# Layer 2 attention: value products of two groups back to back, a cycle later, and the output a cycle later

## What was changed

The value products of groups 2 and 3 of the batch before run back to back in cycle 1, those of groups 0 and 1 in cycle 3 of their own batch; cycles 0 and 2 have none. The turned probabilities keep four groups instead of two. VectorE divides o in cycle 1 instead of cycle 0. The output product moves from cycle 1, position 1, to cycle 2, position 3, in the place of a "rest", and a "rest" takes its old place.

```diff
     2: [[[], [], [("k", 0)], [("xT",), ("rest",)]],
-        [[], [("out",)], [("q", 0)], [("rest",)]],
-        [[], [("k", 1)], [("v", 0, 0), ("rest",)], []],
+        [[], [("rest",)], [("q", 0)], [("rest",)]],
+        [[], [("k", 1)], [("v", 0, 0)], [("out",)]],
         [[], [("v", 1, 0)], [("v", 2, 0)], [("rt",)]]],
...
-        pT = sb("pT", [KT, 2, GH * KC, S])
+        KEPT = 4 if layer == 2 else 2
+        pT = sb("pT", [KT, KEPT, GH * KC, S])
...
         def behind(t, par, i):
+            if layer == 2:
+                if i == 1:
+                    return [(t - 1, 1 - par, 2), (t - 1, 1 - par, 3)] if exists(t - 1) else []
+                return [(t, par, 0), (t, par, 1)] if i == 3 and exists(t) else []
...
-                                               v[:, par, t, head(i, a), :], pT[:, i % 2, KC * a + t, :],
+                                               v[:, par, t, head(i, a), :], pT[:, i % KEPT, KC * a + t, :],
...
-                        if i == 0 and divided and exists(t - 1):
+                        if i == (1 if layer == 2 else 0) and divided and exists(t - 1):
                             divide_o(t - 1)
```

More of the change, by code:

```diff
@@ L1223, in copy_turn @@
                     act.wait_ge(s_turned.sem, s_turned.at(b, TURNS * i + k))
-                    act.activation(pT[:, i % 2, 4 * k:4 * (k + 1), :], full_ps[0:KT, bank_of["turn", i, k], 0:4 * S]
+                    act.activation(pT[:, i % KEPT, 4 * k:4 * (k + 1), :], full_ps[0:KT, bank_of["turn", i, k], 0:4 * S]
                                    .rearrange("p (j s) -> p j s", j=4), ACT.Copy).then_inc(s_pTc[0].sem, 1)
@@ L1517, in copy_turn @@
                     dve.wait_ge(s_turned.sem, s_turned.at(b, TURNS * i + k))
-                    dve.tensor_copy(pT[:, i % 2, 4 * k:4 * (k + 1), :], full_ps[0:KT, bank_at(("turn", i, k), b), 0:4 * S]
+                    dve.tensor_copy(pT[:, i % KEPT, 4 * k:4 * (k + 1), :], full_ps[0:KT, bank_at(("turn", i, k), b), 0:4 * S]
                                     .rearrange("p (j s) -> p j s", j=4)).then_inc(s_pTc[1].sem, 1)
```

## The program it belongs to

```
q = x @ Wq.T + bq ; k = ctx @ Wk.T + bk ; v = ctx @ Wv.T + bv
q = q * cos + rotate_half(q) * sin ; k = k * cos + rotate_half(k) * sin
scores = einsum('bqhd,bkhd->bhqk', q, k) / sqrt(16)
probs = softmax(scores) ; o = einsum('bhqk,bkhd->bqhd', probs, v)
x = x + tanh(g_xattn[2]) * (o @ Wo.T + bo)
```

## The kernel as it stood

| what | value |
|---|---|
| median of 3 runs | 2721.7 us (2721.25 to 2722.13) |
| profiled execution | 2722.32 us, span 2720.5 us |
| TensorE busy, whole span | 2594.7 us (95%) |
| 1300 to 1620 us (layer 2 attention): TensorE, VectorE, ScalarE, GpSimd busy | 309.21, 253.54, 225.87, 143.29 us of 320 |
| granted clock there | 1.00 |
| scores began in cycles 3, 0, 1, 2 and 3 again | 1442.68, 1447.69, 1452.22, 1457.54, 1462.87 us |
| last turn of cycle 2 began | 1462.28 us |

### Profiler output for the unedited kernel

One profiled execution on the slowest core, in us unless ns is written; L12 is line 12 of the kernel. 1 busy time (PEld: TensorE's weight loads), 2 busy tenths in 40 slices (PEclk: granted clock), 3 DMA queues, 4 the chain that ended last, 5 costly groups with the idle time before them and its releaser, 6 DMA issues. The chain is left out here.

```text
span 2720.5 us, 56728 instructions
## 1 busy us (share of the span) xinstructions
PE 2594.7 (95%) x19818; PEld 1975.0 (73%) x19818; DVE 1541.3 (57%) x4177; ACT 1306.4 (48%) x3622; POOL 615.9 (23%) x614
## 2 busy tenths in 40 slices
PE   6999989999999999889999998999998999989998
PEld 4777766666666666656677767999996777768887
DVE  4787875555555555536788874233235787842222
ACT  4777763434343434331677763333335777732222
POOL 0666630000000000000544431222221111013332
PEclk8999999999999999999999999999999999999999
DMA  4000003000000000010000007999992000069996
GB/s 125 19 19 18 13 1 118 8 13 7 13 7 14 11 10 7 1 35 1 21 19 24 19 7 263 330 332 323 325 331 50 25 19 24 7 227 304 312 308 223
DMA packets 91811, 267.57 MB, mean 98 GB/s; under 512 B 25068, under 2 KB 50804, under 8 KB 77268
## 3 DMA queue, kind: packets, MB, share of 16 engines
q1 hardware_dynamic: 74356, 242.53, 25.7%
q0 software_dynamic: 13632, 18.62, 3.2%
q10 hardware_dynamic: 3616, 3.67, 0.4%
HBM read 248.13 MB, written 16.65 MB: 97 GB/s over the span
## 5 line engine op out<-in xcount | busy, mean ns | idle before, releaser
L1051 PEld LDWEIGHTS a_full_ps<-ident,a_probs 112*125 112x125 f32 x2688 | 367.8, 190 | 140.9 <-issue 72.7
L2158 PEld LDWEIGHTS m_banks<-m_x_inT,m_w 128*128 128x128 f32 x3824 | 435.1, 192 | 15.2 <-issue 13.5
L2158 PE MATMUL m_banks<-m_x_inT,m_w 128*128 128x128 f32 x3824 | 442.2, 276 | 1.4 <-ACT m_x_inT L2229 0.9
L1217 ACT ACTIVATE a_probs<-a_masked,a_negmax 112x375 f32<-112x375 f32 x512 | 305.9, 599 | 272.0 <-DVE a_negmax L1492 271.9
L1051 PE MATMUL a_full_ps<-ident,a_probs 112*125 112x112 f32 x2688 | 412.7, 280 | 17.7 <-DVE a_pT L1518 9.7
L1518 DVE COPY a_pT<-a_full_ps 125x448 f32<-125x448 f32 x448 | 276.4, 621 | 215.1 <-PE a_full_ps L1051 209.9
L948 PE MATMUL a_full_ps<-attention_room 128*125 128x256 f32 (+1 forms) x960 | 334.4, 475 | 8.7 <-ACT a_qT L1207 2.7
L940 PE MATMUL a_full_ps<-attention_room 128*128 128x375 f32 x896 | 321.4, 487 | 11.4 <-PEq L2001 8.6
L1492 DVE CUSTOM_DVE_ANT_0 a_masked<-a_sc_ps,a_mask_add 112x375 f32<-112x375 f32 x512 | 249.9, 544 | 26.6 <-PE a_sc_ps L1038 25.2
L1217 ACT ACTIVATE a_probs<-a_sc_ps,a_negmax 112x375 f32<-112x375 f32 x384 | 216.9, 576 | 85.2 <-DVE a_negmax L1498 85.0
L1038 PE MATMUL a_sc_ps<-a_kT,a_qT 32*112 32x375 f32 (+1 forms) x1792 | 241.9, 514 | 4.9 <-ACT a_probs L1217 3.6
(11 more groups left out here) (260 smaller groups left out, 3423.6 us busy)
## 6 DMA issues: line engine op xcount, KB each, us to landing
m_w<-in_L2f_w SPq DMA_DIRECT2D x105, 1024.0 KB, 6.5
m_w<-in_L3f_w SPq DMA_DIRECT2D x72, 768.0 KB, 4.8
attention_room<-in_ctxT SPq DMA_DIRECT2D x64, 375.0 KB, 3.1
m_w<-in_L3f_w SPq DMA_DIRECT2D x36, 640.0 KB, 5.7
m_b<-in_L2f_b SPq DMA_DIRECT2D x35, 128.0 KB, 8.0
p_rows<-normed SPq DMA_DIRECT2D x16, 224.0 KB, 6.3
attention_room<-in_L0x_spline_wT SPq DMA_DIRECT2D x1, 2048.0 KB, 10.3
net_room<-in_L1f_w SPq DMA_DIRECT2D x2, 1024.0 KB
```

The costliest lines, as they stand in the source:

```text
L1051: mm = pe.transpose(full_ps[0:KT, bank_at(("turn", i, k), b), (j % 4) * S:(j % 4 + 1) * S], probs[:, i % 2, a, t * KT:(t + 1) * KT], ident ...
L1217: act.activation(probs[:, i % 2, a, 0:SK], src, ACT.Exp, bias=negmax[:, m:m + 1], scale=-1.0 if mask else 1.0, accum_out=rowsum[:, par, n: ...
L2158: mm = pe.matmul(ab_ps[:, (par * FC + f) % RING, i * SLOTS:(i + 1) * SLOTS], w[:, par, c, f * P:(f + 1) * P], x_inT[:, c, :], start=(c == ...
```

## A guess before measuring

TensorE was taken as almost gapless, with cycles floored by ScalarE and VectorE. Cycles 4.3 + 4.9 + 6.25 + 5.6 = 21.05 us, 0.86 more a batch, times 15 is 12.9 slower: 2734 us, range 2724 to 2740.

## On the chip

The kernel now needs 0.67% more time.

The changed kernel takes 2740.57 us (median of 4 runs, 2739.47 to 2743.83) against 2721.91 us before. The ratio is 1.0067, with a 95% interval from 1.0052 to 1.0082: 18.7 us slower by the medians. The profiled execution took 2743.83 us with a span of 2742.0 us; its granted clock was 0.985, before 0.984.

A forecast was written before the change was run, and what follows sets the result against it.

The forecast's parts named there:

- the mechanism of cycle 2: Layer 2, cycle 2: the third turn waits for ScalarE's key copy, starts at about 4.9 us, then turn 0.47, output 0.86.
- four terms: Predicted lengths of layer 2's cycles 0, 1, 2 and 3: 4.3, 4.9, 6.25 and 5.6 us, together 21.05 a batch.
- The gains: Layer 2: two pairs save 0.26 us and the division wait of 0.47 goes; 0.73 us a batch, 11.7 over 16.
- Cycle 0 was put at 4.3 us: Layer 2, cycle 0: loses its 0.71 us product but falls only from 4.53, as the next scores need the exponentials.
- Cycle 1 was put at 4.9: Layer 2, cycle 1: 0.58 us more product, 0.86 and 0.47 less, plus a short query product wait.
- The short wait of the query product: Layer 2, cycle 1: the query product waits briefly for a bank; no separate size was given.
- the forecast's other terms: Layer 2, cycle 1, from 5.32 us: product adds 0.58, output takes away 0.86, division wait takes away 0.47.
- Cycle 2 was put at 6.25: Layer 2, cycle 2: about 6.25 us with the output behind the third turn, 0.9 more than before.
- Cycle 3 was put at 5.6: Layer 2, cycle 3: grows by 0.58 us to 5.6 with the added value product.
- the forecast's own 0.86 us: Layer 2, whole batch: predicted growth from 20.19 to 21.05 us.
- The other side: Layer 2: early key copy and exponentials let cycles without products shrink fully; 11.7 us gained, 2710 us; chance of faster 0.07.

## Looking back

### Why the prediction was right in direction and too small in size

**The main cause.** The change takes work of TensorE out of cycles that cannot get shorter, because a use there waits until VectorE or ScalarE has copied its PSUM bank out, and puts it where it adds its full length. The product taken out of cycle 0 gave back 0.01 us, since VectorE's copies hold that cycle; the one taken into cycle 3 cost 0.53. The output stands at the end of cycle 2, behind a turn that waits for ScalarE's copy of the keys: that cycle became 1.05 us longer, though a product had left it, and cycle 1, which the output left and a product entered, only 0.29 us shorter. That is 1.28 us more for each batch and 18.49 us over the stage, of 18.7 in all. Each part loses alone: with only the pairs the batch took 21.11 us, with only the output moved 20.92, against 20.18 before.

**Forecast slower, 2734 us; measured 2740.57.** The direction held, and so did the mechanism of cycle 2; in cycle 0 the forecast named the wrong engine, and three of its four terms were too small. 12.9 us were forecast and 18.7 came, just past the end of the range at 2740.

**The gains were sized rightly and were real.** A pair was read from layer 3 as 1.29 us against 1.42 for two single products; it took 1.28. The wait of 0.47 us for the division of o went away (6.7 us in 14 waits before, none after). Three kinds of waits for a PSUM bank whose last user hadn't been copied out took 15.8 us, where before two of the kinds took 2.9.

**Cycle 0 was put at 4.3 us and took 4.52: the largest missed term.** This is the step that failed: the forecast let the exponentials hold the cycle, and early. In fact VectorE does: its row maxima end 2.75 us after the scores; then come the copy of the first turn, the normalisation of x and the copy of the second turn, and the turn of x needs that turn's bank. With the maxima of this cycle cut to half the columns it fell to 4.02 us, and only there did the next scores wait for the exponentials, 0.23 us behind the end of the fourth. In the changed kernel that exponential ends 4.18 us after the scores, which by an estimate from these figures allows 4.41: so about half of the missed 0.22 us is VectorE's, and the other half is that the exponentials themselves were put too early. The same cut in the kernel before changed its cycle by 0.04 us, from 4.53 to 4.49, since with the product in it TensorE's own work takes 4.49. The two limits lay so close that the trace of before shows no wait there that would have given VectorE away; but its rows show VectorE's second copy ending 0.08 us before the turn of x that needs its bank.

**Cycle 1 was put at 4.9 and took 5.03.** The short wait of the query product for VectorE's copy of the first turn was foreseen, but too short: the forecast's other terms make 4.57 us, which leaves 0.33 for it. The query product now starts 1.41 us after the start of the two turns ahead of it, where two turns without a wait take 0.96, and it takes 0.98 us until the next turn begins, not the 0.89 of before: 0.54 us in all, of which 0.28 shows as idle time. Against that, the end of the wait for the division gave 0.54 us from start to start, not the 0.47 of idle time.

**Cycle 2 was put at 6.25 and took 6.38.** The mechanism was as forecast: the third turn stands in the bank of the keys, waits 0.41 us for their copy and starts 4.93 us after the scores. That turn took 0.50 us and the output behind it 0.96 up to the next scores, where the forecast had 0.47 and 0.86. The 0.86 is the output in its old place, ahead of a turn; the 0.47 isn't found in the rows that it points to, where the turn ahead of the output takes 0.53. With the keys copied between ScalarE's second and third exponential the cycle fell to 5.74 us, and the kernel took 2731.88 us, a ratio of 1.0026 to before instead of 1.0067. The Trainium skill, Perfetto Trace Analysis, section Optimizing Tensor Performance, says that independent matmul groups should rotate through PSUM banks so that the copy of one overlaps the next. The trace shows what this needs besides: the uses do rotate, but the copy of this bank was queued behind four exponentials, and the next use of it waited 0.41 us.

**Cycle 3 was put at 5.6 and took 5.53**, the added product at the cost of the second half of a pair.

**The sum.** The four terms miss by 0.22 + 0.13 + 0.13 - 0.07 = 0.41 us a batch, 5.7 us over the 14 batches that show the full difference (the forecast counted 15). With the forecast's own 0.86 us (14 times 0.86 = 12.0) and the two ends (0.09 in the first batch, 0.52 in the last cycle 3) that makes 18.3 of the 18.49 us of the stage.

**The other side.** The forecast's way to a faster kernel, 2710 us, was that the cycles without products shrink by the whole product. They don't: with the pairs in cycles 1 and 3, or in cycles 0 and 2 (20.97 us a batch), and the full row maxima, no cycle without a product became more than 0.34 us shorter, though 0.71 us or more of TensorE's work had left it.

The Trainium skill, Perfetto Trace Analysis, section Optimization Strategy, advises to find the gaps of the engine in question and what releases it, and says that a gap that repeats can mean too little PSUM for the next tile. The three waits of the changed kernel repeat so, 15 or 16 times each, but the one for the copy of the keys went away by the order of ScalarE's work alone, with the same banks. In the steady part of the kernel before only the wait for the division shows, and its other limits had to be read from VectorE's and ScalarE's rows.

### What to carry to other kernels

Moving work of the busiest engine between the steps of a pipeline pays only if the step that it leaves is held by that engine: for each step write down both its own sum of work and the time at which the other engines release the next, and expect the larger of the two. A step in which both are equal shows no waits and still has nothing to give, as cycle 0 did here (4.49 and 4.53 us). When a use moves to another place of a rotation, look up who had that bank last and where its copy stands in the copying engine's order.

### What was not expected

Row maxima over half of the columns take more than half of the time: two of them took 1.01 us together instead of 1.79, so 0.78 us less and not the 0.9 expected. And a product of eight matmuls that has waited for its bank takes 0.98 us until the next turn starts instead of 0.89: the delay is about 0.1 us more than the idle time shown, in the value projection of cycle 2 as well (0.96 us from 1467.31 to 1468.27 with the keys copied early, after a wait of 0.17, against 0.87 for the same projection without a wait in cycle 3 of the kernel with the change). Why was not tested.
